# Expert rows kept in slot order, with the routing undone by gathers at the end instead of scatters on the way

### What is the reference?

```python
scores = xf @ Wr + br                                    # xf: 2048 tokens x 128
_, top_idx = jax.lax.top_k(scores, 2)
mask = jax.nn.one_hot(top_idx, 8).sum(-2) > 0
router_weights = softmax(where(mask, scores, -inf))
h = gelu(einsum('td,edp->etp', xf, W1) + b1)             # 128 -> 512
y = einsum('etp,epd->etd', h, W2) + b2                   # 512 -> 128
out = einsum('te,etd->td', router_weights, y)
x = x + gb * out
```

### Which lines change?

- Expert rows go to `scratch_y` in slot order, by a plain transfer of SP for each slot. The scatter, its index `to_i`, and the dump area are gone.
- After all slots are stored, GpSimd issues 32 indirect gathers, one for each choice of each token tile (16 tiles of 128 tokens), with `where_i` as the index.
- The last step runs by token tile instead of by quarter.
- All 39 gathers of slot rows are issued ahead, without scatters between them. `NS` is 39 instead of 40.
- The table product has one column per slot instead of two, all in one accumulation, and is converted in one operation.
- The softmax weights and the low parts of the last two weight chunks are computed after the slot table instead of before it.

```diff
-NS = 2 * B * N // P + E
+NS = (2 * B * N + E * (P - 1)) // P
...
# SyncE
-            for i in range(RING):
-                sp.wait_ge(put_sem[i], 16 * (NS // RING))
-            for c in range(CH):
-                sp.dma_start(pairs[:, CT * c:CT * (c + 1)].rearrange("p t a d -> p t (a d)"),
-                             sY[2 * CT * P * c:2 * CT * P * (c + 1)].rearrange("(t p a) d -> p t (a d)", p=P, a=2))\
-                  .then_inc(ld_pair[c], 16)
-            for c in range(CH):
-                sp.wait_ge(fin_done, c + 1)
-                sp.dma_start(out[CT * c:CT * (c + 1)].rearrange("t p d -> p t d"), acc[:, CT * c:CT * (c + 1), :]).then_inc(out_done, 16)
+            for s in range(NS):
+                sp.wait_ge(y_done, s + 3)
+                sp.dma_start(sY[P * s:P * (s + 1)], ybuf[:, s % RING]).then_inc(put_sem[s % RING], 16)
+            for t in range(TILES):
+                sp.wait_ge(fin_done, t + 1)
+                sp.dma_start(out[t], acc[:, t, :]).then_inc(out_done, 16)
...
# GpSimd
-            def scatter(s):
-
-                gp.wait_ge(y_done, s + 3)
-                if s >= RING // 2:
-                    r = s - RING // 2
-                    gp.wait_ge(put_sem[r % RING], 16 * (r // RING) + 16)
-                    gp.sem_inc(row_free, 1)
-                gp.indirect_dma_start(out=sY, out_offset=bass.IndirectOffsetOnAxis(ap=to_i[:, s:s + 1], axis=0),
-                                      in_=ybuf[:, s % RING], in_offset=None,
-                                      bounds_check=2 * TILES * P + NS * P - 1, oob_is_err=False).then_inc(put_sem[s % RING], 16)
+            def fetch_choice(k):
+
+                t, a = k // 2, k % 2
+                if k >= RING:
+                    gp.wait_ge(back_sem[k % RING], 16 * (k // RING))
+                gp.indirect_dma_start(out=pairs[:, t, a], out_offset=None, in_=sY,
+                                      in_offset=bass.IndirectOffsetOnAxis(ap=where_i[:, a, t:t + 1], axis=0),
+                                      bounds_check=NS * P - 1, oob_is_err=False).then_inc(back_sem[k % RING], 16)
...
-            for s in range(AHEAD):
+            for s in range(NS):
                 gather(s)
-            for s in range(NS):
-                if s + AHEAD < NS:
-                    gather(s + AHEAD)
-                scatter(s)
+            for i in range(RING):
+                gp.wait_ge(put_sem[i], 16 * len(range(i, NS, RING)))
+            for k in range(2 * TILES):
+                fetch_choice(k)
...
# VectorE, before the experts
-            for j in (6, 7):
-                chunk_lo(j)
             v.wait_ge(sc_ps, CH)
...
-            v.wait_ge(exp_done, 1)
-            link(nc.vector.tensor_tensor(rk, rk, cand, ALU.mult))
-            link(nc.vector.tensor_reduce(out=mx[:], in_=rk, axis=AX.X, op=ALU.add))
-            link(nc.vector.reciprocal(mx[:], mx[:]))
-            nc.vector.tensor_tensor(wts, rk, every(mx[:]), ALU.mult).then_inc(w_ready, 1)
...
             v.wait_ge(table_ps, 1)
-            link(nc.vector.tensor_copy(at_slot.rearrange("p a b s -> p (a b s)"), ps[:, 7, 0:4 * NS]))
...
-            nc.vector.tensor_tensor(to_i, used_f, to_f, ALU.add).then_inc(idx_done, 1)
+            nc.vector.tensor_copy(tok_i, ps[:, 7, 0:NS]).then_inc(idx_done, 1)
+
+            for j in (6, 7):
+                chunk_lo(j)
+            v.wait_ge(exp_done, 1)
+            link(nc.vector.tensor_tensor(rk, rk, cand, ALU.mult))
...
# VectorE, the end
+            v.wait_ge(w_ready, 1)
+            for t in range(TILES):
+                k = 2 * t + 1
+                v.wait_ge(half_done, t + 1)
+                v.wait_ge(back_sem[k % RING], 16 * (k // RING) + 16)
+                nc.vector.scalar_tensor_tensor(out=acc[:, t, :], in0=pairs[:, t, 1, :], scalar=w12[:, 1, t:t + 1],
+                                               in1=acc[:, t, :], op0=ALU.mult, op1=ALU.add).then_inc(weighted_done, 1)
...
```

More of the change, by code:

```diff
@@ L71 @@
 SPLIT_AT = (9, 10, 11, 12, 14, 15)
-NS = 2 * B * N // P + E
+NS = (2 * B * N + E * (P - 1)) // P
 RING = 8
 OWNERS = 8
-AHEAD = 6
-NTAB = 2 * P + E + 16 + P + NS + TILES + NS
+NTAB = 2 * P + E + 16 + P + NS + TILES
 def adaln_block(nc, x, wqkT, wkeT, wvT, woT, w1, b1T, w2, b2, wr, br, cT, wmod, ident, half_count, index_order, tables, out):
@@ L179, in adaln_block @@
         hot_row = late(Cf, 7168, [2, TILES, P], F16)
-        hot_tile = late(Cf, 9216, [2, TILES, 2, NS], F16)
+        hot_tile = late(Cf, 9216, [2, TILES, NS], F16)
         ybuf = late(Cf, 10496, [RING, D], F32)
@@ L194, in adaln_block @@
         T_LT, T_PRE, T_SEL, T_THR, T_COL, T_SLOT = 0, P, 2 * P, 2 * P + E, 2 * P + E + 16, 3 * P + E + 16
-        T_TOK, T_DUMP = T_SLOT + NS, T_SLOT + NS + TILES
+        T_TOK = T_SLOT + NS
         cums = [late(Cf, 1040 * (1 + 8 * b), [N], F32) for b in range(B)]
@@ L238, in adaln_block @@
         tile_f = view(29536, [2, TILES], F32)
[L239 to L242, removed]
         past = view(30784, [NS, E], F32)
@@ L246, in adaln_block @@
         tok_i = view(32384, [NS], U32)
-        to_i = view(32544, [NS], U32)
         picks = view(0, [2, TILES, E], F32)
@@ L257, in adaln_block @@
         sH = nc.dram_tensor("scratch_h", [TILES * P, 2 * D], F16, kind="Internal").ap()
-        sY = nc.dram_tensor("scratch_y", [2 * TILES * P + NS * P, D], F32, kind="Internal").ap()
+        sY = nc.dram_tensor("scratch_y", [NS * P, D], F32, kind="Internal").ap()
         ld_c = sem("c_loaded")
@@ L374, in adaln_block @@
         got_sem = [sem(f"rows_gathered{i}") for i in range(RING)]
+        back_sem = [sem(f"choices_gathered{i}") for i in range(RING)]
         xt_ps = sem("slot_rows_transposed")
@@ L377, in adaln_block @@
         y_done = sem("expert_rows")
-        put_sem = [sem(f"rows_scattered{i}") for i in range(RING)]
-        row_free = sem("expert_row_buffer_free")
+        put_sem = [sem(f"expert_rows_stored{i}") for i in range(RING)]
         b2_cleared = sem("b2_rows_cleared")
         b2_split = sem("b2_rows_as_f16")
-        ld_pair = [sem(f"pairs_loaded{i}") for i in range(CH)]
-        base_done = sem("residual_and_b2")
         weighted_done = sem("second_choice_weighted")
@@ L471, in _ @@
                              rows16[:, CT * c:CT * (c + 1)].rearrange("p t a d -> p t (a d)")).then_inc(rows_stored, 16)
-            for i in range(RING):
-                sp.wait_ge(put_sem[i], 16 * (NS // RING))
-            for c in range(CH):
-                sp.dma_start(pairs[:, CT * c:CT * (c + 1)].rearrange("p t a d -> p t (a d)"),
-                             sY[2 * CT * P * c:2 * CT * P * (c + 1)].rearrange("(t p a) d -> p t (a d)", p=P, a=2))\
-                  .then_inc(ld_pair[c], 16)
-            for c in range(CH):
-                sp.wait_ge(fin_done, c + 1)
-                sp.dma_start(out[CT * c:CT * (c + 1)].rearrange("t p d -> p t d"), acc[:, CT * c:CT * (c + 1), :]).then_inc(out_done, 16)
-            sp.wait_ge(out_done, 16 * CH)
+            for s in range(NS):
[4 more added lines that the diff above has]
+                sp.dma_start(out[t], acc[:, t, :]).then_inc(out_done, 16)
+            sp.wait_ge(out_done, 16 * TILES)
         @block.gpsimd
@@ L582, in _ @@
             gp.wait_ge(b2_split, 5)
-            gp.sem_inc(row_free, RING)
             gp.wait_ge(rows_stored, 16 * CH)
             gp.wait_ge(idx_done, 1)
-            for s in range(AHEAD):
+            for s in range(NS):
                 gather(s)
-            for s in range(NS):
-                if s + AHEAD < NS:
-                    gather(s + AHEAD)
-                scatter(s)
+            for i in range(RING):
+                gp.wait_ge(put_sem[i], 16 * len(range(i, NS, RING)))
+            for k in range(2 * TILES):
+                fetch_choice(k)
         @block.scalar
@@ L723, in _ @@
             act.wait_ge(w_ready, 1)
[L724 to L728, removed]
+            for t in range(TILES):
+                act.wait_ge(back_sem[2 * t % RING], 16 * (2 * t // RING) + 16)
+                nc.scalar.activation(acc[:, t, :], pairs[:, t, 0, :], ACT.Copy, scale=w12[:, 0, t:t + 1]).then_inc(half_done, 1)
         @block.vector
@@ L1027, in _ @@
             link(nc.vector.tensor_copy(tile_f, tile_i))
+            slots = lambda ap: ap.to_broadcast([P, 2, TILES, NS])
+            link(nc.vector.tensor_tensor(hot_tile, slots(tile_f[:, :, :, None]),
+                                         slots(tab[:, None, None, T_SLOT:T_SLOT + NS]), ALU.is_equal))
+            nc.vector.tensor_tensor(hot_tile, hot_tile, slots(tab[:, None, T_TOK:T_TOK + TILES, None]), ALU.mult)
             for a in range(2):
-                nc.vector.tensor_tensor(hot_tile[:, a, :, 1, :], tile_f[:, a, :, None].to_broadcast([P, TILES, NS]),
-                                        tab[:, None, T_SLOT:T_SLOT + NS].to_broadcast([P, TILES, NS]), ALU.is_equal)
@@ L1031, in _ @@
[L1031 to L1034, removed]
-            v.wait_ge(table_ps, 1)
```

(33 more changed lines are left out.)

### What did one profiled run look like?

One profiled execution on the slowest core, in us unless ns is written; L12 is line 12 of the kernel. 1 busy time (PEld: TensorE's weight loads), 2 busy tenths in 40 slices (PEclk: granted clock), 3 DMA queues, 4 the chain that ended last, 5 costly groups with the idle time before them and its releaser, 6 DMA issues.

```text
span 553.3 us, 20244 instructions
## 1 busy us (share of the span) xinstructions
PE 418.8 (76%) x8320; PEld 331.9 (60%) x8320; DVE 412.7 (75%) x642; ACT 320.6 (58%) x475; POOL 238.0 (43%) x234
## 2 busy tenths in 40 slices
PE   2664999999999999999959577761303999999840
PEld 2322777778787887777757467660303776666630
DVE  5798799888989899999939867888882444444417
ACT  3457777877887788887838354662210544444313
POOL 2140444455443444345403354570005677777730
PEclk9889899999999999999979978996655999999985
DMA  7001411111111112122201100000201111111225
GB/s 272 11 6 47 130 42 37 40 38 35 39 39 37 36 35 76 45 75 74 74 16 42 40 1 0 0 2 1 77 0 30 40 51 49 54 50 52 49 94 159
DMA packets 22456, 27.57 MB, mean 50 GB/s; under 512 B 6754, under 2 KB 15330, under 8 KB 22244
## 3 DMA queue, kind: packets, MB, share of 16 engines
q1 hardware_dynamic: 19812, 21.09, 13.2%
q0 software_dynamic: 2560, 5.25, 3.2%
HBM read 13.21 MB, written 4.72 MB: 32 GB/s over the span
## 4 chain that ended last, share of the span: by engine, by line
PE 42%; DVE 27%; ACT 8%; issue 8%; POOL 6%; DMA 5%; SPq 2%; POOLq 0%; DVEq 0%; ACTq 0%
PE ps L1208 6%; DVE arena L866 5%; PE ps L1193 5%; ACT arena L662 5%; PE ps L1209 5%; PE ps L1210 4%; DVE arena L918 4%; PE ps L1098 3%; POOL scratch_y L566 3%; DMA C<-scratch_h,arena 3%; PE ps L1100 3%; PE ps L1099 2%; PE ps L1242 2%; PE ps L1299 2%; SPq L436 2%
## 5 line engine op out<-in xcount | busy, mean ns | idle before, releaser
L513 POOL TENSOR_SCALAR_AFFINE_SELECT arena<-arena 128x256 f32<-128x256 f32 (+1 forms) x112 | 106.6, 970 | 166.2 <-ACT arena L662 165.9
L866 DVE TENSOR_TENSOR arena<-arena 128x1024 f16<-128x1024 f32 x128 | 160.6, 1275 | 17.1 <-POOL arena L513 10.1
L662 ACT ACTIVATE arena<-ps,sqb 128x1024 f32<-128x1024 f32 x128 | 135.4, 1113 | 20.1 <-PE ps L1229 18.1
L1208 PEld LDWEIGHTS ps<-arena 128*128 128x128 bf16 x896 | 82.5, 97 | 30.1 <-issue 24.4
L1208 PE MATMUL ps<-arena 128*128 128x65 f16 x896 | 96.2, 195 | 1.6 <-DVE arena L866 1.0
L1209 PE MATMUL ps<-arena 128*128 128x64 f16 x896 | 95.3, 196 | 0.0
L1210 PE MATMUL ps<-arena 128*128 128x65 f16 x896 | 94.7, 192 | 0.0
L720 ACT ACTIVATE arena<-ps,b1s 128x128 f32<-128x128 f32 x160 | 45.6, 367 | 79.9 <-PE ps L1100 79.8
L1210 PEld LDWEIGHTS ps<-arena 128*128 128x128 f16 x896 | 84.1, 100 | 0.0
L1209 PEld LDWEIGHTS ps<-arena 128*128 128x128 bf16 x896 | 84.1, 98 | 0.0
L555 POOL DMA_INDIRECT C<-scratch_h,arena x40 | 41.4, 1035 | 57.4 <-DVE arena L1043 45.5
(11 more groups left out here) (239 smaller groups left out, 1319.3 us busy)
## 6 DMA issues: line engine op xcount, KB each, us to landing
arena<-w_dram SPq DMA_DIRECT2D x8, 512.0 KB, 3.6
arena<-w2h SPq DMA_DIRECT2D x64, 32.0 KB, 2.3
arena<-w2l SPq DMA_DIRECT2D x64, 32.0 KB, 2.1
C<-scratch_y SPq DMA_DIRECT2D x4, 512.0 KB, 5.4
xs<-x_dram SPq DMA_DIRECT2D x4, 256.0 KB, 3.7
arena<-wvT_dram SPq DMA_DIRECT2D x1, 1024.0 KB, 8.5
arena<-w1h SPq DMA_DIRECT2D x32, 32.0 KB, 2.0
arena<-w1l SPq DMA_DIRECT2D x32, 32.0 KB, 2.0
```

The lines of the kernel that those rows point to most:

```text
L513: return nc.gpsimd.affine_select(out=ap, in_=ap, compare_op=ALU.is_ge, fill=0.0, base=0, pattern=[[0, ap.shape[1]], [1, P]], channel_multi ...
L662: nc.scalar.activation(A32[g % A_BUFS], Sb[i % S_BUFS], ACT.Square, bias=sqb[:, 0:1], scale=SQ_SCALE).then_inc(sq_done, 1)
L866: nc.vector.tensor_tensor(Alo[g % A_BUFS], a, hi, ALU.subtract).then_inc(lo_done, 1)
L1208: mm(y, hi[rows, off:off + P], vv[:, 0:HD + 1], start=first and m == 0, stop=True, skip_group_check=True)
```

### What were the times without the change?

| | |
|---|---|
| median of 3 runs | 556.48 us |
| profiled execution | 555.0 us, span 553.3 us |
| TensorE (PE) busy | 418.8 us, 76% |
| VectorE (DVE) busy | 412.7 us, 75% |
| ScalarE (ACT) busy | 320.6 us, 58% |
| GpSimd (POOL) busy | 238.0 us, 43% |
| gathers of slot rows, POOL L555 | 40, 41.4 us busy |
| scatters of expert rows, POOL L566 | 40, 42.7 us busy |
| first slot's transposes on PE | 424.8 us |
| last expert row copied by DVE | 531.9 us |

### Faster or slower?

The edit cost 2.2% of the run time.

The changed kernel takes 567.88 us, median of 4 runs (567.64 to 569.73), against 556.82 us for the kernel before in the same comparison: a ratio of 1.022 (95% interval 1.019 to 1.0249), slower by 11.1 us. On another chip it took 569.45 us against 555.95 us, a ratio of 1.0248 (1.0208 to 1.0288). The prediction said 571.5 us, 567 to 577. The profiled execution has a span of 568.0 us (553.3 before), 14.7 us longer.

The account below looks back on a forecast made before the run. The prediction took the expert stage to start bound by TensorE and end bound by GpSimd, whose serial gathers then set the tail. Front -4.7, loop -8.4, tail +28 summed to +15 us: 571.5 us, range 567 to 577.

Parts of the forecast that it names:

- this stretch would grow by 28 us: Tail, last expert row to end: about 49.3 us instead of 21.4, since 32 gathers issue one after another on GpSimd.
- 2.4 us for the store: Start of the tail: the last expert row's store takes 2.4 us, like the last scatter's 2.24.
- 40.6 for the steps of the gathers: Tail: GpSimd issues the gathers by token one after another, 31 x 1.31 = 40.6 us.
- 2.6 until the last lands: Tail: 2.6 us until the last of the 32 gathers has landed.
- 0.9 for the last tile: End of the tail: 0.9 us of work for the last token tile after its gather lands.
- 2.7 for its output: Very end of the tail: 2.7 us for the output of the last token tile.
- strongest rival: Tail: gathers issue at 0.75 us rather than 1.30, taking 17 us off, ending near 554 us; given little chance.
- 39 slots at 2.52 us gain 8.4 us: Expert loop: without scatters, 39 tiles instead of 40 at about 2.52 us, from 107 to some 99 us.
- The front: Stretch ahead of the expert loop: taken to gain 4.7 us, part of the savings hiding behind TensorE's register loads.
- the wait for the exponentials: Front: VectorE no longer waits 2.38 us for the exponentials.
- the low parts of the weights: Front: computing these later gains 1.4 us; they ran to 395.5 us, the router's products being ready at 393.9.
- a shorter table: Front: the slot table is shorter, worth the remaining 0.9 us, partly hidden behind TensorE's register loads.

### Why was the prediction right, and where its terms were off?

**The cause of the slower time.** The change moves the routing of the results behind the last expert row. 32 indirect gathers then run one after another on the one GpSimd queue, at 1.30 us each, and nothing but their own small arithmetic is left to run beside them. The stretch from the last expert row to the end grew from 21.4 to 49.9 us. With these gathers replaced by four bulk loads and all else of the change in place, the stretch is 22.8 us and the kernel takes 542.82 us, 13.0 us less than the kernel before on that chip. So the gathers cost some 27 us and the rest of the change gives back about half of that. The forecast was that this stretch would grow by 28 us because 32 gathers issue one after another; it was right by mechanism and size (+28.5). Its terms were 2.4 us for the store, 40.6 for the steps of the gathers, 2.6 until the last lands, 0.9 for the last tile and 2.7 for its output; they measured 2.5, 40.3, 2.5, 1.1 and 3.5.

**What a gather costs.** The forecast took the pace from the gathers of slot rows before the loop, 1.00 us and 0.30 us of issue. In the tail the starts lie 1.30 us apart through all 32. It is the instruction on GpSimd that costs, not the data: with half the bytes in each gather the pace was 1.31 us, with 64 rows instead of 128 it was 1.25 us. The forecast named as its strongest rival that gathers with nothing between them issue at 0.75 us; that did not occur.

The Trainium skill, "DMA: Bandwidth & Descriptors", section "SWDGE vs HWDGE vs iDMA", says that for a DMA issued from GpSimd a core of that engine computes the descriptors in software, while plain DMAs of the sync and scalar engines get theirs from hardware. The trace agrees as far as it can show: the indirect transfers keep GpSimd busy for 1.0 us each, and with the expert rows on SyncE's plain stores the loop is bound by TensorE. The Trainium skill, "Perfetto Trace Analysis", section "DMA Instruction — SWDGE (GPSIMD)", says that the profiled end of such an instruction is the end of descriptor generation and not of the data's movement. Here the last gather's instruction ends 0.99 us after its start and its data lands after 2.48 us, which agrees.

**The expert loop.** The forecast was that without the scatters GpSimd no longer bounds the later part, and that 39 slots at 2.52 us gain 8.4 us (39 slots at 2.52 us are 98.3 us, which would be 8.8). The mechanism was right; the size was too small: 11.0 us (107.1 to 96.1). The step that failed is the pace of 2.52 us a slot, taken from the early part of the loop (436 to 466 us) as if TensorE alone had set it. TensorE did 321 matmuls there; with plain stores in the kernel before, and nothing else changed, it did 335 in the same window with GpSimd just as busy, 2.42 us a slot. In the kernel before, GpSimd was already full in that window: 23 transfers with 23.28 us of work and 0.30 us ahead of each make 30.2 us, about 2.6 us a slot. Its gathers stood in line behind scatters, and TensorE's weight loads for the transposes waited for them, 1.6 us in the early window and 9.5 us from 440 to 530. That TensorE ran at 2.52 us there by using up the six gathers issued ahead is my reading; no run shows it apart. Plain stores alone brought the loop to 98.7 us for 40 slots, a gain of 8.4 us; the other 2.6 us are about the missing 40th slot. That 8.4 stands in both places is chance: the forecast's 8.4 held the 40th slot as well.

**The front.** The forecast was 4.7 us: 2.4 for the wait for the exponentials, 1.4 for the low parts of the weights, and the rest, 0.9, for a shorter table, of which a part was already taken to hide behind TensorE's register reads. The loop started 2.8 us earlier in the span, 3.6 us earlier if counted from the end of attention, which came 0.8 us later in this execution. Two parts were right: VectorE read the ranks those same 3.6 us earlier. The step that failed is the 0.9 us for the shorter table. The table's products ended 3.8 us earlier in the span and the indices were ready 5.3 us earlier, but after the products TensorE's sequencer still reads the owners of the later slots into registers, and the first slot waits for that: 9.0 us for 23 owners, where it was 8.0 us for 24 in the kernel before. So the longer wait took back the microsecond that the shorter table gained; why it grew with one read fewer is open. That the reads make the wait is shown: with 8 of them moved ahead of the table it was 5.8 us, and the kernel took 566.52 us against 569.45 us on the same chip, 2.9 us less.

The Trainium skill, "DMA: Bandwidth & Descriptors", section "Latency and other measured facts", gives about 0.6 us as the floor of a `tensor_load`, which the compiler unrolls by four to spread. If the reads here are of that kind, as I take them to be, they come out below that figure, at 0.40 us each in a group of eight, by the difference above; no run here shows one alone.

**The sum.** The forecast had the front 1.9 us too good, the loop 2.6 us too poor and the tail 0.5 us too good: by luck the errors cancel in the profiled pair, +14.7 us against a forecast of +15. The medians differ by 11.1 us on one chip and 13.5 us on another, so the forecast of 571.5 us was 3.6 us above the measured 567.88. In which stretch executions of one kernel differ by 2 to 3 us was not located in full; the end of attention alone lay between 376.4 and 379.0 us among the profiled executions of all kernels here.

### What carries over to other kernels?

An indirect transfer cost its queue about 1.3 us of GpSimd time here, and nearly as much with half the bytes or half the rows, so ask where GpSimd has idle time under other work: 40 scatters inside the loop cost 8.4 us, and 32 gathers behind it cost 27 us, though they are fewer. Before moving work out of a loop, find what will still run beside it in its new place; here each 2.6 us of two gathers had only the 0.9 us of arithmetic of a token tile beside them. And an engine that is busy for nearly all of a window (TensorE, 28.87 of 30 us) can still be held back by late data: compare its instruction count with that of a window where the suspect is absent (321 matmuls against 335).

### What did the hardware show that I had not expected?

- A gather of 64 rows holds GpSimd for 0.94 us, one of 128 rows for 1.00 us, and 256-byte rows cost what 512-byte rows do. In these two runs the price is almost all per instruction.
- Reads of slot owners into registers on TensorE's sequencer took 0.34 to 0.40 us each and appear in the views above only as a wait with the releaser "issue". 23 of them made a gap of 9.0 us in which TensorE did nothing; its granted clock over the windows of 400 to 420 us was 0.50 of full speed, which is 1.2 GHz.
- TensorE's rate in the expert loop is the same, 334 to 336 matmuls in 30 us, whether GpSimd is issuing gathers (23.3 us busy) or is idle (0.5 us busy). The gathers' traffic did not slow it; gathers that came late behind scatters on one queue did.
